# A two-pass graph kernel on one core: which queue carries which quadrants of adj in the first row block

### What does this kernel compute?

```python
# x, h: (8192, 128); adj: (8192, 8192); W: (128, 128); b: (128,); float32
def layer0(x, adj, h):
    return 0.9 * (adj @ x) + 0.1 * h
def layer1(X, A, W, b):
    A_hat = A + eye(n)
    d = A_hat.sum(axis=1) ** (-0.5)
    return (d[:, None] * A_hat * d[None, :]) @ X @ W.T + b
x = layernorm(x + layer0(x, adj, h))
x = layernorm(x + layer1(x, adj, W, b))
```

### Which lines change?

The split of a load's quadrants becomes a function of the load. For the first eight loads, those of the first row block, SP issues quadrant 0 and ACT quadrants 1, 2 and 3; for all others it stays two and two. x stays on SP. Nothing else in the order of the issues or in their waits is changed.

```diff
-        SP_QUADRANTS, ACT_QUADRANTS = (0, 1), (2, 3)
+        def sp_quadrants(f):
+
+            return (0,) if f.first < GROUPS else (0, 1)
+
+        def act_quadrants(f):
+            return (1, 2, 3) if f.first < GROUPS else (2, 3)
...
             for n in range(FETCHED_FIRST):
                 load_x(n)
-                load_quadrants(sp, FETCHES[n], SP_QUADRANTS)
+                load_quadrants(sp, FETCHES[n], sp_quadrants(FETCHES[n]))
...
-                        load_quadrants(sp, f, SP_QUADRANTS)
+                        load_quadrants(sp, f, sp_quadrants(f))
                         if f.first + 1 < GROUPS:
                             load_x(f.first + 1)
...
-            load_quadrants(act, FETCHES[0], ACT_QUADRANTS)
-            load_quadrants(act, FETCHES[1], ACT_QUADRANTS)
+            load_quadrants(act, FETCHES[0], act_quadrants(FETCHES[0]))
+            load_quadrants(act, FETCHES[1], act_quadrants(FETCHES[1]))
             act.wait_ge(consts_ready, 3)
             nc.scalar.activation(std[:, 0, :], ident[:, 0:R], ACT.Sqrt)
             raise_x(0)
-            load_quadrants(act, FETCHES[2], ACT_QUADRANTS)
+            load_quadrants(act, FETCHES[2], act_quadrants(FETCHES[2]))
...
-                        load_quadrants(act, f, ACT_QUADRANTS)
+                        load_quadrants(act, f, act_quadrants(f))
```

### What did one profiled run look like?

How to read it: one execution, slowest core, us unless ns; L and a number is a source line. 1 busy time by engine, 2 the same in 40 slices (tenths; PEclk the granted TensorE clock), 3 DMA queues, 4 the chain that set the end, 5 groups by cost and what they waited for, 6 DMA issues and landing times.

```text
span 1622.5 us, 19672 instructions
## 1 busy us (share of the span) xinstructions
PE 1523.3 (94%) x6417; PEld 1156.7 (71%) x6417; DVE 1246.0 (77%) x1422; ACT 859.5 (53%) x1035; POOL 1284.3 (79%) x666
## 2 busy tenths in 40 slices
PE   2779999999999999999999999999999999989997
PEld 1456677777777787877878788887888766656664
DVE  3778878777776687786877777787776669999997
ACT  2446655554554555555565555555545455555564
POOL 4889989788787788787887778787777778888886
PEclk9889999999999999999999999999999999999999
DMA  9999999999999898999999799899988999999993
GB/s 246 267 296 325 331 318 316 286 308 293 282 274 283 235 293 249 278 287 268 266 257 293 225 279 271 236 296 241 264 235 234 298 333 338 333 341 344 347 336 105
DMA packets 470406, 458.63 MB, mean 283 GB/s; under 512 B 17440, under 2 KB 460064, under 8 KB 470304
## 3 DMA queue, kind: packets, MB, share of 16 engines
q1 hardware_dynamic: 239648, 230.85, 51.1%
q10 hardware_dynamic: 230656, 226.53, 48.2%
HBM read 442.63 MB, written 14.68 MB: 282 GB/s over the span
## 4 chain that ended last, share of the span: by engine, by line
PE 67%; POOL 11%; issue 7%; DVE 5%; DMA 4%; ACT 3%; SPq 3%; ACTq 1%; POOLq 0%; DVEq 0%
PE acc_x L633 11%; PE acc_x L626 11%; PE acc_x L627 11%; POOL a_lo L531 10%; PE acc_u L633 9%; PE acc_u L627 9%; PE acc_u L626 9%; PE acc_x L642 5%; DVE single L901 2%; SPq L498 2%; DMA x_stage<-in_x_dram 2%; ACT a_hi L771 2%; DMA single<-in_adj_dram 1%; SPq L358 1%; PE aux L723 1%
## 5 line engine op out<-in xcount | busy, mean ns | idle before, releaser
L531 POOL TENSOR_TENSOR a_lo<-single,a_hi 128x1024 fp32r<-128x1024 f32 x506 | 1206.9, 2406 | 291.4 <-ACT a_hi L771 155.6
L771 ACT ACTIVATE a_hi<-single 128x1024 fp32r<-128x1024 f32 x506 | 534.1, 1059 | 494.8 <-DVE single L901 297.8
L901 DVE STREAM_TRANSPOSE single<-single 128x1024 f32<-128x1024 f32 x610 | 728.5, 1216 | 48.9 <-DMA single<-in_adj_dram 48.6
L626 PE MATMUL acc_x<-a_hi,xs 128*128 128x512 f32 x1000 | 424.8, 425 | 4.3 <-ACT a_hi L771 4.3
L906 DVE TENSOR_TENSOR a_lo<-a_ps,a_hi 128x1024 fp32r<-128x1024 f32 x190 | 231.6, 1219 | 250.6 <-PE acc_u L633 126.7
L627 PE MATMUL acc_x<-a_hi,xs 128*128 128x512 f32 x1000 | 393.1, 393 | 0.0
L633 PE MATMUL acc_x<-a_lo,xs 128*128 128x512 f32 x1000 | 360.5, 406 | 24.0 <-POOL a_lo L531 23.8
L771 ACT ACTIVATE a_hi<-a_ps 128x1024 fp32r<-128x1024 f32 x190 | 194.6, 1024 | 134.9 <-PE acc_u L633 55.8
L627 PE MATMUL acc_u<-a_hi,us 128*128 128x512 f32 x672 | 261.5, 389 | 0.0
L626 PE MATMUL acc_u<-a_hi,us 128*128 128x512 f32 x672 | 261.5, 389 | 0.0
L633 PE MATMUL acc_u<-a_lo,us 128*128 128x512 f32 x672 | 244.0, 390 | 0.5 <-POOL a_lo L531 0.5
(11 more groups left out here) (68 smaller groups left out, 708.8 us busy)
## 6 DMA issues: line engine op xcount, KB each, us to landing
single<-in_adj_dram ACTq DMA_DIRECT2D x400, 512.0 KB, 8.9
single<-in_adj_dram SPq DMA_DIRECT2D x400, 512.0 KB, 8.8
x_stage<-in_x_dram SPq DMA_DIRECT2D x32, 128.0 KB, 11.2
part<-rowbuf SPq DMA_DIRECT2D x24, 128.0 KB, 7.3
part<-rowbuf ACTq DMA_DIRECT2D x24, 128.0 KB, 5.7
rowbuf<-in_L_gnn_h_dram SPq DMA_DIRECT2D x16, 128.0 KB, 8.5
rowbuf<-in_x_dram SPq DMA_DIRECT2D x16, 128.0 KB, 8.4
rowbuf<-in_L_gnn_h_dram ACTq DMA_DIRECT2D x16, 128.0 KB, 6.1
```

The source lines that it names most:

```text
L531: nc.gpsimd.tensor_tensor(in_bands(lo_tiles(s)), by_tile(a_view(s)), in_bands(hi_tiles(s)).bitcast(fp32), ALU.subtract).then_inc(lo_pool, 1)
L626: nc.tensor.matmul(bank[:, :], high[:, tile + t, :], moving, start=first and t == 0, stop=False)
L771: nc.scalar.activation(in_bands(hi_tiles(s)), source, ACT.Copy).then_inc(hi_ready, 1)
L901: nc.vector.transpose(a_view(s), a_view(s)).then_inc(turned, 1)
```

### How long did it take before?

| what | value |
|---|---|
| median of 3 runs | 1622.88 us (1618.87 to 1625.36) |
| the profiled execution's own time | 1624.29 us |
| its span in the trace | 1622.5 us |
| PE busy | 1523.3 us (94%) |
| POOL busy | 1284.3 us (79%) |
| DVE busy | 1246.0 us (77%) |
| ACT busy | 859.5 us (53%) |
| moved by DMA | 458.63 MB, mean 283 GB/s |

### What was predicted before the run?

The prediction took transfers feeding TensorE to bound the first 110 us. A gain of 4 to 8 us at most, less 1 to 2 us for issues, was put as 1622.9 minus 6, giving 1617 us, range 1608 to 1625.

### Faster or slower?

The edit cost 0.74% of the run time.

| | before | after |
|---|---|---|
| median | 1624.48 us (1618.87 to 1629.1, 5 runs) | 1638.99 us (1633.45 to 1647.08, 5 runs) |
| ratio, 95% interval | | 1.0074 (1.0046 to 1.0101) |
| the profiled execution, its span | 1624.29 us, 1622.5 us | 1647.08 us, 1645.3 us |

The kernel became slower by 0.74%. The profile of after is of the longest of its five executions.

What follows compares the result with a forecast made beforehand.

Steps and rivals of the forecast that it cites:

- What bounds the first stage: In the first 110 us TensorE is fed by transfers; ACT stood still 41.9 us before raising x.
- The total stays: First 110 us: moving a quadrant (1.8% per group) takes SP from 6.6 to 4.8, ACT 3.6 to 5.4, total unchanged.
- Level queues bring x earlier: First row block: with balanced queues two to four quadrants come after the last x, gaining 4 to 8 us at most.
- The sum: Whole kernel: 1622.9 minus 6, predicted as 1617 us.
- 1 to 2 us for the issues: On ACT: eight more issues at 0.43 us, which can stall ahead of its arithmetic; 1 to 2 us off the gain.
- The way to the other side: ACT's queue fills, eight triples stall 1 to 3 us each, about 1631 us; slower by over 0.5% had chance 0.11.
- A saving or loss at the start survives: After 120 us TensorE is 9 tenths busy nearly throughout, so a saving before that should survive to the end.

### Why was the prediction wrong?

The prediction said 1617 us (1608 to 1625), 6 us faster; the change took 1638.99 us against 1624.48 us, 1.0074 times as long. The main cause: in the first row block the change put transfers side by side that both write partitions 0 to 63, quadrant 0 on SP's queue and quadrant 1 of the next load on ACT's. While they run, all 16 DMA engines together move 197 to 203 GB/s, where opposite halves give 344 to 350. The mean of the first 110 us fell from 266 to 240 GB/s, the last x was raised at 95.58 in place of 85.95 us, and the lag stayed to the end. With ACT's three quadrants issued as 2, 3, 1 and nothing else different, the last x came at 82.93 us and the kernel took 1.0005 times as long as before.

- **What bounds the first stage: right.** It forecast that the start is fed by transfers and that ACT stands for x. That wait was 41.9 us before, and grew to 47.0 us when the transfers slowed.
- **"The total stays": the step that failed.** It took a queue's share of the engines' time for a price of its bytes (3.5% per MB on ACT's queue), and moved a quadrant from one queue to the other at that price, so that the work to be done would stay what it was. With the change, ACT's queue used 61.6% for 15.15 MB, 4.1% per MB, and in the first 110 us the 16 engines, busy for the same share (111.1% against 110.7%), moved 2.9 MB less. The price isn't the quadrant's own: before the change a packet of 1 KB took 60 ns beside one of the other half of the partitions and 81 ns beside one of its own half. The change raised the share of packets without a partner in the other half from 26% to 68%. The mean of 266 GB/s was itself a mixture of stretches at 344 to 350 and at 195 to 212; short windows of the trace of before showed it, and an average over 110 us hid it.
- **Level queues bring x earlier, by 4 to 8 us: right in direction, with little in the time.** With ACT's order 2, 3, 1 the queues are nearly as level as with the change (60.1% and 50.2%); the last x came 3.0 us earlier than before and the time was that of before. With adj two and two as before and x split as well (SP brings its quadrants 0 and 1, ACT 2 and 3), the queues are level and no packets of the two share a half: the last x came 11.5 us earlier and the kernel took 0.9913 times as long as before, 1614.09 us, as the rate rose to 302 GB/s. That run changed balance and halves together, so it doesn't show what balance alone is worth.
- **The sum: 6 us was high by its own terms.** 4 to 8 us of gain less 1 to 2 us for the issues is 2 to 7 us. The error is small beside that of the step that failed.
- **The way to the other side: right in its sign, wrong in its cause.** It blamed ACT's issues for a time of 1631 us. ACT's issues did stall (three issues in a row took 3.69 us at 75 us). But the order 2, 3, 1 has just as many issues on ACT and the split of x has more, with pairs of up to 5.0 us; neither is slower than before. The 1 to 2 us taken off for this were never measured by themselves.
- **A saving or loss at the start survives: right for the large ones.** Against before, the end of the first row block lay 9.5 us later with the change, and 14.5 us earlier with x split by halves; the last sum of the first pass 11.2 us later and 13.9 us earlier; the medians 14.5 us higher and 15.0 us lower. A small saving did not survive: with the order 2, 3, 1 the first row block ended 3.2 us earlier and the first pass 0.8 us earlier, with no gain in the time.

What the Trainium skill says on its page "SBUF — State Buffer", section "Door 1: The DMA port swizzle (why `[64,N]` ≈ `[32,N]`)", fits the slow stretches: partitions 0 to 63 reach only the eight even ports and 64 to 127 the eight odd ones, and it gives 196 GB/s for a transfer to 64 partitions. The traces here agree, with 195 to 212 GB/s while one half is written. The same page, under "Can I just issue two DMAs to hit both halves?", says that two transfers to opposite halves gain only 6% and serialise. Here they don't: 344 to 350 GB/s with quadrants 0 and 1 on one queue and 2 and 3 on the other, and the measurement decides.

What stays open: with quadrants 0 and 3 on SP's queue and 2 and 1 on ACT's, in this order, the two queues were to write opposite halves at any time, yet the kernel took 1.0035 times as long as before. 43% of its packets had no partner in the other half, but those that had one took 69 ns in place of 60, and no run shows why. The change was timed twice, at 1.0074 and 1.0041 times the kernel before, with intervals that overlap (1.0046 to 1.0101 and 1.0022 to 1.0061). Its own medians are 1638.99 and 1637.63 us, those of the kernel before 1624.48 and 1629.10 us; the loss is clear of noise in both, its size only to within some 0.3%.

### What carries over to other kernels?

When transfers to some of the partitions run from two queues, ask which ones are under way together, and let each queue keep to its half, 0 to 63 or 64 to 127. Level queues count for less than pairs that don't meet in one half: look at GB/s in windows of 2 us before moving bytes between queues, since a mean over a stage can mix rates that differ by 1.7 times. A queue's share of DMA time is no price per byte.

### What was unexpected of the hardware?

- With quadrants of 32 partitions on two queues: 344 to 350 GB/s where the queues write opposite halves, 197 to 203 GB/s where both write one half, and hardly more where one queue alone writes it (195 and 212 GB/s). The engines show a share of 1.10 to 1.14 in all of these, so the share doesn't tell a good stretch from a bad one; the GB/s beside it do.
- The order of three issues on one queue, with the same bytes, was worth 12.65 us at the last x. The two queues run nearly in step while both have work: each starts about as many packets as the other (195 and 196 from 25 to 27 us with the change), and with the change quadrant 0 of one load met quadrant 1 of the next, load after load.
